# Preparing the first attention units inside the gather, and starting without a set-up block

**Trace summary.** One profiled execution on the slowest core, in us unless ns is written; L12 is line 12 of the kernel. 1 busy time (PEld: TensorE's weight loads), 2 busy tenths in 40 slices (PEclk: granted clock), 3 DMA queues, 4 the chain that ended last, 5 costly groups with the idle time before them and its releaser, 6 DMA issues. The chain is left out here.

```text
span 1523.1 us, 112200 instructions
## 1 busy us (share of the span) xinstructions
PE 1132.6 (74%) x50971; PEld 823.2 (54%) x50971; DVE 1017.8 (67%) x2475; ACT 712.2 (47%) x1397; POOL 739.3 (49%) x607
## 2 busy tenths in 40 slices
PE   2600195999999999469379999999999980241998
PEld 2500132667777676223268888888888870031443
DVE  6998673999999999656346666666666654454341
ACT  3810132566666666223247777677677760011230
POOL 1300102999999999110447677677777740000120
PEclk9655597999999999779579999999999995555999
DMA  4610362323222232186345555555555532412001
GB/s 139 211 31 4 82 158 41 79 73 76 72 73 72 71 74 61 35 150 101 84 108 141 137 144 140 143 142 135 145 140 141 136 92 61 162 29 56 0 1 28
DMA packets 102658, 143.38 MB, mean 94 GB/s; under 512 B 20380, under 2 KB 89624, under 8 KB 102552
## 3 DMA queue, kind: packets, MB, share of 16 engines
q1 hardware_dynamic: 92168, 119.14, 32.1%
q10 hardware_dynamic: 7856, 12.00, 3.6%
q0 software_dynamic: 2528, 11.01, 2.2%
HBM read 47.90 MB, written 7.41 MB: 36 GB/s over the span
## 5 line engine op out<-in xcount | busy, mean ns | idle before, releaser
L771 POOL TENSOR_TENSOR probs<-exps,point_inv 128x480 f32<-128x480 f32 x352 | 358.6, 1039 | 185.3 <-DVE point_inv L1028 147.3
L698 POOL TENSOR_TENSOR vectors<-sorted_rows,centre 128x960 f16<-128x960 f32 x176 | 333.6, 1896 | 12.8 <-DMA centre<-feats_scratch 12.8
L797 ACT ACTIVATE mapped<-ps_mapped 128x512 f32<-128x512 f32 x352 | 206.7, 595 | 100.0 <-PE ps_mapped L916 99.6
L948 PE MATMUL outs<-probsT,mapped 128*32 128x30 f32 x16896 | 228.8, 198 | 13.9 <-issue 12.8
L804 ACT ACTIVATE probsT<-ps_probsT 128x512 f32<-128x512 f32 x352 | 189.8, 590 | 67.5 <-PE ps_probsT L926 66.9
L1015 DVE TENSOR_REDUCE row_max<-scores 128x32 f32<-128x320 f32 x176 | 85.1, 483 | 202.7 <-PE scores L894 202.3
L948 PEld LDWEIGHTS outs<-probsT,mapped 128*32 128x32 f32 x16896 | 198.3, 110 | 39.7 <-issue 31.3
L894 PE MATMUL scores<-by_head,apart_points 128*30 128x40 f16 x16896 | 189.0, 186 | 34.5 <-DMA by_head<-vectors 29.2
L926 PE MATMUL ps_probsT<-ident,probs 128*128 128x128 f32 x1408 | 192.2, 280 | 28.0 <-issue 26.2
L894 PEld LDWEIGHTS scores<-by_head,apart_points 128*30 128x30 f16 x16896 | 164.4, 93 | 63.3 <-DMA by_head<-vectors 31.5
L926 PEld LDWEIGHTS ps_probsT<-ident,probs 128*128 128x128 f32 x1408 | 153.8, 143 | 40.2 <-issue 33.1
(11 more groups left out here) (269 smaller groups left out, 1437.4 us busy)
## 6 DMA issues: line engine op xcount, KB each, us to landing
by_head<-vectors SPq DMA_DIRECT2D x704, 60.0 KB, 2.0
twice<-vectors SPq DMA_DIRECT2D x264, 120.0 KB
ordered<-orders_scratch SPq DMA_DIRECT2D x32, 512.0 KB, 8.4
twice<-vectors ACTq DMA_DIRECT2D x88, 120.0 KB
centre<-feats_scratch SPq DMA_DIRECT2D x120, 64.0 KB
mixed<-feats_scratch SPq DMA_DIRECT2D x4, 1024.0 KB, 9.1
raw<-in_L_ffn_down_wq POOLq DMA_DIRECT2D x4, 896.0 KB, 5.1
raw<-in_L_ffn_gate_wq POOLq DMA_DIRECT2D x4, 768.0 KB, 6.9
```

What stands on the lines that cost most here:

```text
L698: ins = eng.tensor_tensor(vectors[:, n % VSLOTS].rearrange("p (s c j) -> p s c j", s=STRIPS, j=WIN), rows, mids, ALU.subtract)
L771: gp.tensor_tensor(probs[:, n % 2, groups, 0:BLK].rearrange("p b (q j) -> p b q j", q=TRI), exps[:, n % 2, groups].unsqueeze(2).broadcast_ ...
L797: sc.activation(mapped[:, n % 2, k * PER_MAP:(k + 1) * PER_MAP, :], ps_mapped[k % 2][:].rearrange("p (b o) -> p b o", o=O), ACT.Copy).then ...
L948: ins = mm(outs[slot][go * O + oh * C:go * O + (oh + 1) * C, gh * DATA + e * BLK:gh * DATA + (e + 1) * BLK], mapped[:, slot, strip * SUBS ...
```

**Old kernel.**

| | us |
|---|---|
| median of 3 runs | 1528.7 (1525.79 to 1529.41) |
| the profiled execution | 1524.89 |
| its span, first to last instruction | 1523.1 |
| TensorE busy | 1132.6 |
| VectorE busy | 1017.8 |
| GpSimd busy | 739.3 |
| ScalarE busy | 712.2 |
| mean granted TensorE clock | 0.872 of full speed |

**Task.**

```python
inds_sorted = _sorted_indices(coords.transpose(0, 2, 1))   # 4 space-filling orders of 512 points, 16 batches
inds_list = [_window_inds(s) for s in inds_sorted]         # windows of 10 neighbours in each order
...
# _get_graph_features, once for each layer
gf = jnp.concatenate([center, neigh - center], axis=-1)    # per method
x16 = x.astype(jnp.float16).astype(jnp.float32)
scores = jnp.einsum('bihd,bjhd->bhij', qh, qh) / np.float32(np.sqrt(headdim))
attn = jax.nn.softmax(scores, axis=-1)
out = jnp.einsum('bhij,bjhd->bihd', attn, qh).reshape(B * N, k, total)
fused = out @ W_lin.T + b_lin
...
h1 = jnp.einsum('oc,bnkc->bonk', W_conv1, g1)              # W_conv and W_lin are multiplied ahead in the kernel
h1 = _lrelu(_instance_norm(h1, (2, 3)))
feats1 = h1.max(axis=-1)
```

**Patch.**

`setup` is gone. Its coordinate loads now open `sort_and_prepare`, two quarters on each of two queues; constants and weight products are made in that block too, with VectorE's part of the products placed behind its 32 sorting steps. The scaling of the products moved into each layer's gather. The gather also loads the centres of the first pair, makes the vectors of units 0 to 2, spreads units 0 and 1 and copies them with gaps; the attention starts with these counted as done. The last two batches are finished in the attention block.

```diff
@@ sort_and_prepare @@
         @block.sync
         def _(sp):
+            load_coords(sp, 0)
+            load_coords(sp, 1)
+            for i in range(2):
+                sp.dma_start(w_lin[i][:], g["w_lin"][i]).then_inc(weights_in[i], 16)
+                sp.dma_start(w_conv[i][:], g["w_conv"][i]).then_inc(weights_in[i], 16)
...
         @block.gpsimd
...
             for n, (name, i, m) in enumerate(loads):
+                if n == 2:
+                    for tile in (g["apart_points"][:], ...):
+                        gp.memset(tile.bitcast(F32), 0.0)
...
         @block.scalar
         def _(act):
+            load_coords(act, 2)
+            load_coords(act, 3)
...
         @block.vector
...
+            for i in range(2):
+                dve.wait_ge(weights_in[i], 48)
+                far, close_by = (w_lin[i][:, n * C * METHODS:(n + 1) * C * METHODS] for n in range(2))
+                vec.tensor_copy(w_lin_heads[i][:, 1], close_by.rearrange("k (h f m) -> k h m f", h=HEADS, m=METHODS))
...
             dve.wait_ge(halves_joined, 16)
@@ gather_windows @@
-        rest = sb("rest", [P, RT, 4, P], F32)
+        rest = rows[:].rearrange("p t (c f) -> p t c f", c=4)
...
                 load_orders(b)
+                if b == ORDERS:
+                    for piece in range(2 * HEADS):
+                        load_centre(sp, g, layer, centre, 0, piece, centre_in)
+            for n in range(HSLOTS):
+                sp.wait_ge(vectors_made, n + 1)
+                for h in range(HEADS):
+                    head = slice(32 * h, 32 * h + 32)
+                    sp.dma_start(by_head[head, n, h, :], vectors[head, n, :]).then_inc(heads_in, 16)
+            sp.wait_ge(heads_in, 16 * HEADS * HSLOTS)
...
+            pool.wait_ge(centre_in, 16 * 2 * HEADS)
+            pool.wait_ge(batches_done, 1)
+            for n in range(AHEAD):
+                pool.wait_ge(hot_ready, 4 * (7 + 2 * n))
+                ins = gp.tensor_tensor(vectors[:, n].rearrange("p (s c j) -> p s c j", s=STRIPS, j=WIN),
+                                       unit_rows(sorted_rows, n), unit_centres(centre, n), ALU.subtract)
...
             vec.memset(sorted_rows[:, B * SW:], 0.0)
+            both = g["joined"][layer]
+            link(vec.tensor_scalar(w_low[:], both[:], -1.0, None, ALU.mult))
...
             for b in range(2, B):
                 make_hot(b)
-            finish_batches(0, B - 3)
-            finish_batches(B - 3, B)
+                if b == 5:
+                    dve.wait_ge(rows_ready, 2)
+                    finish_batches(nc, g, sorted_rows, 0, 2, chain).then_inc(batches_done, 1)
+            dve.wait_ge(rows_ready, LATE)
+            finish_batches(nc, g, sorted_rows, 2, LATE, chain)
...
                 copy_rows(b, b % 2)
+                if b == 1:
+                    act.wait_ge(w_ready, 1)
...
+                if 11 <= b < 11 + ASLOTS:
+                    n = b - 11
+                    act.wait_ge(vectors_made, n + 1)
+                    nc.scalar.activation(spaced(g["apart_points"], n), vectors[:, n].rearrange("p (c j) -> p c j", j=WIN),
+                                         ACT.Copy)
+                    if layer == 1:
+                        for copy in range(4):
+                            double_one(act, g, n, copy, twice_in)
@@ window_attention @@
-            for piece in range(HEADS):
-                load_centre(sp, 0, piece)
-            spread_heads(0)
...
-            for n in range(AHEAD):
-                make_vectors(pool, gp, n)
...
-            vec.memset(once[:], 0.0).then_inc(closed, 2)
+            vec.memset(once[:, 0:1], 0.0).then_inc(vectors_ready, AHEAD)
+            vec.memset(once[:, 1:2], 0.0).then_inc(apart_ready, ASLOTS)
...
+            finish_batches(nc, g, sorted_rows, LATE, B, Step(dve, late_step)).then_inc(ends_ready, 1)
@@ program @@
-                setup(nc, g)
                 sort_and_prepare(nc, g)
```

More of the change, by code:

```diff
@@ L49 @@
 ORDERS = 4
+LATE = B - 2
 UNIT = STRIPS * POINTS
@@ L282, in _ @@
             ins.then_inc(scales_ready, 1)
+            for i, O in enumerate(g["O"]):
+                pe.wait_ge(conv_ready, i + 1)
+                pe.wait_ge(lin_ready, i + 1)
+                near = w_lin_heads[i][:, 1].rearrange("k h m f -> k (h m f)")
+                for heads in range(2):
+                    for part in range(2):
+                        mm(misc[i][64 * part:64 * part + 64, 64 * (heads + 1):64 * (heads + 1) + O],
+                           near[:, 64 * heads:64 * heads + 64], w_convT[i][:], start=True, stop=True, skip_group_check=True)
+                mm(misc[i][:, 192:192 + O], w_lin_heads[i][:, 0].rearrange("k h m f -> k (h m f)"), w_convT[i][:],
+                   start=True, stop=True)
+                for go in range(P // O):
+                    ins = mm(misc[i][go * O:(go + 1) * O, 448:449], w_convT[i][:], b_lin[i][:], start=True, stop=True,
+                             skip_group_check=True)
+                ins.then_inc(joined, 1)
         @block.vector
         def _(dve):
+            vec = nc.vector
+            chain = Step(dve, made)
+            link = chain.then_wait
+            chain.count = 1
+            dve.wait_ge(made, 1)
+            chain.then_wait(vec.tensor_scalar(method[:], number[:, 0:1], 3, 3, ALU.logical_shift_right, ALU.bitwise_and))
+            for m in range(2):
+                vec.tensor_scalar(g["of_method"][:, m:m + 1], method[:], float(m), None, ALU.is_equal)
+            chain.then_wait(vec.tensor_scalar(number[:], number[:], 4, 1, ALU.logical_shift_right, ALU.bitwise_and))
+            halves = [v[:].rearrange("p (r j b) -> p r j b", j=2, b=B) for v in (g["apart"], number)]
+            vec.tensor_scalar(halves[0][:, :, 0, :], halves[1][:, :, 0, :], -MASK, None, ALU.mult)
+            vec.tensor_scalar(halves[0][:, :, 1, :], halves[1][:, :, 1, :], MASK, -MASK, ALU.mult, ALU.add)
             chain = Step(dve, step)
             link = chain.then_wait
-            vec = nc.vector
             dve.wait_ge(coords_in, 192)
@@ L524, in _ @@
                 make_hot(b)
[L525 to L539, removed]
-            finish_batches(0, B - 3)
-            finish_batches(B - 3, B)
+                if b == 5:
[3 more added lines that the diff above has]
+            finish_batches(nc, g, sorted_rows, 2, LATE, chain)
         @block.tensor
         def _(pe):
+            pe.wait_ge(w_top_ready, 1)
+            nc.tensor.transpose(permuted[0:1, 0, 0:P], w_top[:], g["ident"][:]).then_inc(top_turned, 1)
+            pe.wait_ge(top_ready, 1)
+            nc.tensor.matmul(permuted[:, 1, 0:1], ones_row[:], top[:], start=True, stop=True).then_inc(top_spread, 1)
             for t in range(RT):
@@ L613, in _ @@
                 copy_rows(b, b % 2)
+                if b == 1:
+                    act.wait_ge(w_ready, 1)
+                    for h in range(HEADS):
+                        for part in range(2):
+                            at = slice(64 * part + 32 * (h % 2), 64 * part + 32 * (h % 2) + 32)
+                            head = slice(32 * h, 32 * h + 32)
+                            if layer == 0:
+                                nc.scalar.activation(g["w_wide"][head, part, head], w_halves[head, h // 2, part], ACT.Copy)
+                            else:
+                                nc.scalar.activation(g["w_near"][1][at, h], w_halves[at, h // 2, part], ACT.Copy)
@@ new lines, in unit_rows, with unit_centres, batch_centres @@
+def unit_rows(sorted_rows, n):
+    pair, u = divmod(n, UNITS)
+    return bass.AP(sorted_rows.tensor, sorted_rows.offset + 2 * pair * SW + u * POINTS,
+                   [sorted_rows.ap[0], [HALF_ROW, STRIPS], [1, POINTS], [1, WIN]])
+def unit_centres(centre, n):
+    row = centre[:, 0:1]
+    return bass.AP(row.tensor, row.offset + n % UNITS * POINTS,
+                   [row.ap[0], [STRIP, STRIPS], [1, POINTS], [0, WIN]])
+def batch_centres(centre):
+    return centre[:, 0:2 * N].rearrange("p (e c) -> p e c", e=2)[:, :, 0:BACK].unsqueeze(3).broadcast_to([P, 2, BACK, WIN])
@@ new lines, in load_centre, with spaced @@
+def load_centre(engine, g, layer, tile, pair, piece, loaded):
+    e, h = divmod(piece, HEADS)
+    feats = g["feats"]
+    src = bass.AP(feats.tensor, feats.offset + (2 * pair + e) * (P * N) + (layer * C + 8 * h) * N,
+                  [[0, METHODS], [N, 8], [1, N]])
+    engine.dma_start(tile[32 * h:32 * h + 32, e * N:(e + 1) * N], src).then_inc(loaded, 16)
+def spaced(apart, n):
+    at = (n % ASLOTS) * APART + 2 * WIN
+    return apart[:, at:at + UNIT * BLK].rearrange("p (c j) -> p c j", j=BLK)[:, :, 0:WIN]
@@ new lines, in double_one, with finish_batches @@
+def double_one(engine, g, n, copy, landed):
+    heads, part = divmod(copy, 2)
+    engine.dma_start(g["twice"][64 * part:64 * part + 64, n % TSLOTS, heads, :],
+                     g["vectors"][64 * heads:64 * heads + 64, n % VSLOTS, :]).then_inc(landed, 16)
+def finish_batches(nc, g, sorted_rows, start, stop, chain):
```

(28 more changed lines are left out.)

352 lines of the change are left out of this document (135 added, 217 removed).

**Estimate beforehand.** The end was taken as set by the opening block and each layer's seam between gather and attention. Gains less costs, 14.4 + (15 - 4) + (17 - 9) = 33.4 us, gave about 1495 us, range 1481 to 1508.

**Outcome.** Change in run time: -3.0%.

| | before | after |
|---|---|---|
| median, us | 1528.26 (4 runs, 1525.79 to 1529.41) | 1482.65 (4 runs, 1481.04 to 1483.51) |
| ratio to before | | 0.9702, 95% interval 0.9686 to 0.9719 |
| span of the profiled execution | 1523.1 | 1480.8 |
| mean granted TensorE clock | 0.872 | 0.880 |

A forecast was written before the change was run, and what follows sets the result against it.

The forecast's parts named there:

- the costs: In the gathers: order loads delayed by centre loads, 4 us in each, and ScalarE's copies in layer 1, 5 us more.
- The opening: Opening block: the first reduction of the coordinates starts when they land, at about 6.5 us instead of 20.87; 14.4 us gained.
- Placing the products behind the sorting steps: Behind the sort: about 2.2 us of VectorE work against 2.5 us of waiting for the joined lists; nothing lost.
- The scaling in the gather: About 5.5 us of scaling falls into the 7.9 us for which VectorE waited for the first order row; nothing lost.
- The seams: Between gather and attention: scores start about 1.2 us into the block; layer 0 gains 15 us, layer 1 17 us.
- the first map: Layer 1's attention: the first map no longer waits for its copies, about 2 us gained.
- The order loads: Each gather: eight centre loads, 0.5 MB together, stand in the same queue between the order loads; 4 us lost.
- ScalarE's eight copies: Layer 1's gather: eight issues at about 1.2 us beside two 1 us spacings, 2.5 us free per batch; 5 us lost.
- The other side: First units' GpSimd work, loads and copies lengthen each gather by 18 us or more, ending about 1533 us; slower: 0.03.

**Why the prediction was right, and where it was mis-sized.**

I had predicted 1495 us (1481 to 1508), 33.4 us less; the kernel takes 1482.65 us, 45.6 us less. Direction and places were right, and the time lies near the range's lower end mainly because the costs were put far too high: 13 us in the two gathers, which grew by 2.97.

**The main cause of the outcome.** Three starts no longer wait, and their gains add up along one chain. VectorE's first reduction of the coordinates began at 20.87 us behind a set-up block and begins at 6.78; the first scores of the two attentions came 14.47 and 15.09 us after their block's first matmul, behind centre loads, vectors and their spreading, and come after 0.95 us. Put back one at a time, these cost: a set-up block (without the scaling) 6.3 us, the first units of layer 0 made in the attention 13.7 us, those of layer 1 18.3 us, each give or take 4 to 5 us: together 38.3 us, give or take 10, of 45.5 us (0.0298 of 1527). By the profiles the old block with the scaling started the first gather 7.53 us later than the block put back without it, which fits the remaining 7.2 us; the scaling was not put back by itself.

**The opening, 14.4 us forecast.** The reduction started 14.09 us sooner, and the gather 15.07 us sooner. The prediction took VectorE to work on from the reduction almost without a gap, and had no term for GpSimd's clearings of tiles. They hold up one VectorE instruction in both kernels: before, by 3.56 us (4.12 instead of 0.56 us, at 71.92); after, where they moved close to the head of the block, by 2.95 us (3.12 instead of 0.17, at 10.42). So the loss is only 0.6 us smaller than before, which is most of the 0.98 us gained beyond the reduction, and this was luck. It also means that an earlier reduction alone would gain nothing more: in runs where it began up to 0.9 us later, the instruction behind it ended with the clearings at the same 13.5 us, and the gather began at the same time, within 0.24 us. With the set-up block put back the reduction began 5.60 us later, the clearings ended 7.38 us later, and the gather began 7.54 us later. Placing the products behind the sorting steps was forecast to cost nothing, and did: VectorE's wait for the joined lists there shrank from 2.51 to 0.88 us, and the stretch kept its length. The scaling in the gather was forecast as free and is: VectorE still waits 3.13 us for the first orders behind it, and from the block's first VectorE instruction to the first product it takes 17.25 us, before 17.36.

**The seams, 15 and 17 us forecast.** In layer 0 the gather's tail and the first scores gave 1.17 + 13.52 = 14.7 us, of which the fill of the pipeline, from the first scores to the first close (the first maximum of outs), took 2.49 us back: the prediction had no term for that. With GpSimd's clearing held back behind VectorE's copies 1.23 us of them came back; the rest is open. In layer 1 the tail and the first scores gave 0.82 + 14.14 = 15.0 us, and the fill gave 4.08 us more, where I had put 2 for the first map. With layer 1's units back in the attention, TensorE waited 4.11 us for the doubled copies behind the first scores, which is that term.

**The order loads, forecast to cost 4 us in each gather.** The profiled gathers became 1.93 and 1.04 us longer. Once under way, the products of a batch follow those of the last by 3.76 us. In gather 0 after the change four of these steps are longer, 3.83, 4.68, 4.57 and 3.89 us, and their excess is the 1.93 us. The two long ones are batches 4 and 5, for whose orders VectorE waited 1.94 and 1.83 us, and TensorE then 0.85 and 0.74 us for VectorE. The centre loads were forecast to stand in the queue ahead of these orders, as one more order load. That is so for batch 5 only. The issues by SyncE in the kernel after:

```profile
168.52 10.61 SPq L819 DMA_DIRECT2D centre<-feats_scratch  x8
```

The orders of batch 4 were issued just ahead of them, by 168.48 us, and those of batch 5 from 179.18 us on. Batch 4's orders were on their way at the same time as the centre loads and could be used 4.69 us after batch 3's, where it was 3.59 us before. Both were slowed by much less than a whole order load.

The step of 3.89 us is the one beside GpSimd's first vectors. VectorE's compares (0.75 us each) are held up by these vectors; the next vectors began at 201.39 us and ended at 203.28:

```profile
201.54 2.95 DVE L650 TENSOR_SCALAR hot<-ordered,point 128x2048 bf16<-128x2048 f16 x2 [0.23 <-PE products L716]
```

Over both gathers the compares became 7.0 us longer by this, but VectorE had about 1 us to spare in each batch, and in gather 0 TensorE lost only 0.13 us. In gather 1 all steps are 3.76 us but one of 4.66 us, in which TensorE paused in the middle of a batch, with 0.53 us at 664.82 for which the profile names no wait; the first batches were 0.13 us slower. The order waits there, up to 2.01 us, lengthened no step that can be told apart from this pause.

The cost is also conditional. Where the first two batches took 5.36 us, the remainder of gather 0 was 54.50 us in the kernel after, 1.93 more than before; where they took 7.35 to 8.23 us at a late clock, the remainder was 52.56 or 52.57 us in eight of ten gathers (53.38 in one, 53.04 in the one whose centre loads stood behind batch 8), in six of the eight with the centre loads at the change's place and in two without them. TensorE is then late itself and hides the loads. That the centre loads, and not something else in that queue, are what made the waits was not isolated by a run.

**ScalarE's eight copies, forecast to cost 5 us.** This step failed. The issues did take time, though 0.60 us each and not the 1.2 us that I had read off the start of the old attention, 4.8 us together in the timeline of all engines after the change (the PE rows are the products of batches 13 and 14):

```profile
689.39 2.77 PE L716 MATMUL products<-hot,by_point 128*32 128x512 bf16 x48
689.50 0.61 ACT L741 ACTIVATE sorted_rows<-permuted 128x522 f32<-128x522 f32 x1 [0.44 <-PE permuted L724]
689.50 1.17 ACTq L831 DMA_DIRECT2D twice<-vectors  x2
690.13 1.02 ACT L785 ACTIVATE apart_points<-vectors 128x960 f16<-128x960 f16 x1
690.70 1.27 ACTq L831 DMA_DIRECT2D twice<-vectors  x2
...
692.21 0.60 ACT L746 ACTIVATE gathered<-products 128x512 f32<-128x512 f32 x1 [1.07 <-PE products L716]
...
693.15 2.77 PE L716 MATMUL products<-hot,by_point 128*32 128x512 bf16 x48
...
693.77 1.91 ACTq L831 DMA_DIRECT2D twice<-vectors  x3
```

The eighth issue took 0.47 us at 693.26. TensorE's products keep their step of 3.76 us; the next ones follow at 696.91. The issues stand beside the activations and not behind them (689.50 and 690.13 are inside 689.50 + 1.17), and ScalarE still had 1.07 us left before the next products. I had added issue time and busy time as if they excluded each other, and taken the sum against 2.5 us of slack.

**The other side.** The rival was that loads, copies and GpSimd's work would lengthen each gather by 18 us and end the kernel at about 1533. The gathers are 1.93 and 1.04 us longer. Its sum was also off: with 46.4 us of gains and 36 us of longer gathers it would have been about 1518 us; only with the forecast costs of 13 us on top does it come near 1533.

**What to carry to other kernels.**

Work that stands between two blocks because it is the first of the next one can often be made in the last one, whose engines have gaps; its gain is nearly the whole wait it removes, since the long stage behind does not make up for a late start: from its first to its last close the first attention took 344.88 us with the head start and 345.29 us without. Size the costs of such a move from the gaps of the engine that takes the work: DMA issues beside an engine's busy time, loads by the wait they add at the one consumer that was nearly late. Ask which instruction of a neighbour now stands beside the first one on the path: clearings by GpSimd hold up VectorE here at both ends of the change. Then look at the first microseconds of the new start, where engines that used to be apart now run side by side.

**What the runs showed of the hardware that I had not expected.**

**A VectorE copy or tensor-scalar instruction waits for whole GpSimd instructions, several in a row too.** Float32 copies of 10 and 100 elements took 1.65 and 1.62 us beside GpSimd's clearing of 1.80 us and ended with it (703.11 + 1.65 = 704.76, 702.93 + 1.80 = 704.73 us); four of 8 elements took 2.09 us beside its 1.89 us of vectors (706.94 and 706.77 us). With the clearing held back they took 0.17, 0.21 and 0.38 us in the same place; put further back, the four took 2.77 us, again beside GpSimd's instructions. A reduction of scores from PSUM (709.80) took its usual 0.48 us beside 2.08 us of GpSimd's work on the probabilities (709.64). In the profile the wait shows as a long busy time and not as idle time. The Trainium skill, "SBUF — State Buffer", section "Who interferes with whom", says that a copy in a two-port mode and a GpSimd instruction share one pair of ports under an exclusive lock, whoever starts second being fully blocked. The trace agrees, also for a GpSimd instruction that only writes; in which mode the copies ran it does not tell. In the opening the hold went on over several: VectorE's three-element instruction began at 10.42 us, inside a clearing of 3.32 us (from 9.64), and ended at 13.54 us only when the three clearings that followed without a pause had also ended (13.51).

**The same work at the lower clock, by luck.** The first two batches of gather 0 took 5.36 us in the kernels before and after, and 7.53 us with layer 0's first units made in the attention, although that edit moves nothing ahead of them but the centre loads, which are gone from the queue there. In two kernels whose gather 0 is that of the kernel after they took 8.23 and 7.63 us. The stretch that holds their start, in the kernel after (window, its length, busy us of each engine with counts, granted clock, DMA share, GB/s):

```profile
165.00:175.00 10.00, 6.19 (x76) 4.38 (x80) 5.63 (x10) 4.61 (x9) 4.57 (x5) 0.70 0.75 160
```

and in the kernel with layer 0's units in the attention:

```profile
165.00:175.00 10.00, 5.88 (x44) 3.81 (x48) 5.61 (x9) 4.16 (x8) 4.36 (x4) 0.50 0.82 148
```

Both had stood at 0.50 (1.2 GHz, the lower of the two levels) from 100 us on, with TensorE busy for 2.95 us of the 50 us up to 150. In the one the clock rose within this stretch, in the other after it (0.93 from 175 to 185 us), and 76 against 44 matmuls were started. Over all profiles these two batches took 5.36 to 8.23 us. Yet the gathers differ less than that: at 7.35 us or more the remainder nearly always hid VectorE's waits for orders, at 5.36 us with the centre loads in the gather it did not, in the two gathers of this kind, and gather 0 took 59.86 to 60.80 us in every profiled kernel but that of before (57.93). The late clock and the order waits largely stand in for each other. The widest case was gather 1 of the kernel with the set-up block put back, 5.36 and then 56.94 us; timeline of TensorE there:

```profile
662.47 2.77 PE L751 MATMUL products<-hot,by_point 128*32 128x512 bf16 x48 [0.64 <-DVE hot L685]
...
668.31 4.36 PE L751 MATMUL products<-hot,by_point 128*32 128x512 bf16 x48 [2.01 <-DVE hot L685]
```

TensorE had run up to VectorE, which waited for orders, and stood still twice.

**Pauses without a wait.** Early in each attention TensorE stops for 1.4 to 2.1 us between two matmuls of one group, at 239.88, 251.31, 707.73 and 711.46 us in the kernel after, with nothing in the profile that it waits for ("issue"). They were there before the change too, 4.6 us in two places ahead of the first close of layer 1 (763.31 and 767.17 us), but not between the first scores, ahead of which TensorE had been idle for 13 us. The queue of kind "instruction" moved four packets between 234 and 262 us. That the pauses are the loading of instructions fits, but no run here isolates it; it stays open, and with it the rest of the 2.49 us by which the fill of layer 0's attention grew.
